# Dealing a layer's setup for later batches over the first attention units

**Profile.** The page is one execution under the profiler, slowest core; times in us unless marked ns, Lnnn a source line. Parts: engine busy times, 40 slices in busy tenths (PEclk is TensorE's granted clock), DMA queues, the critical chain, the costliest instruction groups (busy, mean ns, idle before and its releaser), DMA issues.

```text
span 856.5 us, 15136 instructions
## 1 busy us (share of the span) xinstructions
PE 735.5 (86%) x5021; PEld 418.9 (49%) x5021; DVE 556.4 (65%) x2164; ACT 449.2 (52%) x717; POOL 281.7 (33%) x454
## 2 busy tenths in 40 slices
PE   3682789988888989889998999879999999999995
PEld 2571444433435555545555455545555555546543
DVE  4739456556676676667766766756676667676656
ACT  2211223234445666656746665657665665667663
POOL 7102834566321423323231313122332223131421
PEclk9555555558997989899999989899898989898997
DMA  6898300211265342605233343506152423430073
GB/s 156 161 151 257 133 28 29 74 37 38 64 193 166 88 121 57 173 16 147 77 89 119 87 121 84 149 13 173 54 134 80 117 88 83 143 110 4 25 186 116
DMA packets 96261, 88.74 MB, mean 104 GB/s; under 512 B 8368, under 2 KB 83672, under 8 KB 96184
## 3 DMA queue, kind: packets, MB, share of 16 engines
q1 hardware_dynamic: 91432, 78.05, 35.3%
q0 software_dynamic: 4544, 9.35, 3.3%
q10 hardware_dynamic: 208, 0.38, 0.2%
HBM read 50.18 MB, written 21.32 MB: 83 GB/s over the span
## 4 chain that ended last, share of the span: by engine, by line
PE 66%; DVE 19%; SPq 4%; DMA 3%; ACT 3%; POOL 3%; issue 3%; DVEq 0%; ACTq 0%
PE ov L780 18%; PE aux L748 15%; PE aux L838 10%; PE aux L790 6%; DVE maxes L970 5%; DVE junk L971 3%; PE sc L702 3%; SPq L449 3%; PE aux L795 2%; DMA hid<-in_L_ffn_W 2%; PE sc L703 2%; PE sc L704 2%; DVE xrow L1024 2%; DVE maxes L966 2%; PE aux L818 1%
## 5 line engine op out<-in xcount | busy, mean ns | idle before, releaser
L655 ACT ACTIVATE probs<-sc 128x1024 f32<-128x1024 f32 (+3 forms) x384 | 295.2, 810 | 247.8 <-PE sc L766 246.4
L748 PE MATMUL aux<-kT,qT 32*128 32x512 f32 (+3 forms) x768 | 243.9, 483 | 67.5 <-DVE maxes L971 20.7
L568 POOL TENSOR_SCALAR_AFFINE_SELECT probs<-probs 128x256 f32<-128x256 f32 x256 | 103.2, 407 | 384.7 <-ACT probs L655 381.7
L966 DVE TENSOR_REDUCE maxes<-aux 128x1 f32<-128x512 f32 x256 | 163.4, 684 | 63.8 <-PE aux L748 60.7
L970 DVE TENSOR_REDUCE maxes<-aux 128x1 f32<-128x128 f32 (+2 forms) x384 | 161.1, 420 | 66.8 <-PE aux L748 65.8
L748 PEld LDWEIGHTS aux<-kT,qT 32*128 32x128 f32 x768 | 108.5, 205 | 180.3 <-DVE maxes L971 52.8
L780 PE MATMUL ov<-probs,v 128*32 128x512 f32 (+3 forms) x1536 | 185.5, 558 | 4.1 <-POOL probs L568 3.9
L766 PE MATMUL sc<-qT,kT 32*128 32x512 f32 (+3 forms) x768 | 168.9, 462 | 4.8 <-DMA qT<-mT 4.4
L971 DVE CUSTOM_DVE_ANT_0 junk<-aux,cst 128x128 f32<-128x128 f32 x512 | 140.5, 282 | 14.8 <-PE aux L748 13.7
L593 POOL DMA_INDIRECT ys<-ysb,back x78 | 75.7, 971 | 77.6 <-issue 46.4
L838 PEld LDWEIGHTS aux<-w2b,hid 128*128 128x128 f32 x624 | 76.2, 192 | 40.0 <-DVE maxes L971 25.1
(11 more groups left out here) (117 smaller groups left out, 647.8 us busy)
## 6 DMA issues: line engine op xcount, KB each, us to landing
w1b<-w_scr SPq DMA_DIRECT2D x39, 512.0 KB, 4.2
w2b<-in_L_ffn_W SPq DMA_DIRECT2D x39, 256.0 KB, 3.5
xs<-ysb SPq DMA_DIRECT2D x6, 838.5 KB, 18.1
xrow<-in_L_attn_x SPq DMA_DIRECT2D x8, 512.0 KB, 6.6
kT<-kqh SPq DMA_DIRECT2D x32, 128.0 KB, 2.7
qT<-kqh SPq DMA_DIRECT2D x32, 128.0 KB, 2.6
w_scr<-w1b SPq DMA_DIRECT2D x8, 512.0 KB, 2.7
xsin<-xs SPq DMA_DIRECT2D x9, 387.0 KB
```

The lines of the kernel that those rows point to most:

```text
L568: nc.gpsimd.affine_select(out=block_, in_=block_, compare_op=ALU.is_ge, fill=0.0, base=0, pattern=[[0, 2], [1, P]], channel_multiplier=-1) ...
L655: nc.scalar.activation(probs[:, s % 2, 2 * half:2 * half + 2, 0:cols], pair(part)[:, :, 0:cols], ACT.Exp).then_inc(sc_done, 1)
L748: nc.tensor.matmul(bank(part)[:, 0:cols], qT[n % 3][rows, P * i:P * i + P], kT[n % 3][rows, k0:k0 + cols], start=True, stop=True).then_inc ...
L966: nc.vector.reduce_max(maxes[:, i, slot, h:h + 1], bank(part)[:, 0:cols], axis=AX.X).then_inc(aux_d, 1)
```

**Starting point.**

| | before |
|---|---|
| median time, us | 855.95 |
| profiled execution's own time, us | 858.22 |
| span of its profile, us | 856.5 |
| granted clock, mean | 0.851 |
| busy: PE, DVE, ACT, POOL, us | 735.5, 556.4, 449.2, 281.7 |

**Computes.**

```python
# x: (4, 1024, 128) f32; 16 heads of 8; 8 experts, top 2, inner width 512
xn = _layernorm(x, axis=-1)
# _L0_attn_ref(xn, ...)
qkv = x @ w_qkv
q, k, v = jnp.split(qkv, 3, axis=-1)          # each to (4, 16, 1024, 8)
wei = jnp.einsum('bhqd,bhkd->bhqk', q, k) * scale
wei = softmax(jnp.where(causal, wei, -inf))
out = jnp.einsum('bhqk,bhkd->bhqd', wei, v) ... @ w_proj + b_proj
# _L0_ffn_ref(xn, ...)
logits = xt @ Wg.T
topk_logits, topk_idx = jax.lax.top_k(logits, 2)
w = softmax(topk_logits);  gates = zeros.at[rows, topk_idx].add(w)
h = gelu(einsum('th,ehi->tei', xt, W1) + b1, approximate=False)
o = einsum('tei,eih->teh', h, W2) + b2
y = einsum('te,teh->th', gates, o)
return x + attention + y
```

**Modification.** Only batch 0 is prepared before unit 0, and only value products of its tiles. The setup of the other batches, the split of W1, the clearing of the slots (now 13 transfers, one for each 768 slots, in place of 6) and the routing (cut into 12 pieces) are put into steps of units 0 and 1 by a table. The scatters run from step 10 of unit 1 to step 7 of unit 3. The expert groups lie in units 4 to 14 (11, not 12). The maxima run ahead as one stream with a new number for each step. Norms of batches 1 to 3 go from VectorE to GpSimd. The first relay's query part is issued by ScalarE and the zero rows of the first three are left to the earlier memset. The scratch tiles of the routing lie in other buffers. The products that only keep TensorE busy (`warm`) become, in units without experts, four products of 512 columns in place of three of 128.

```diff
-FFN_UNIT = list(range(3, UNITS - 1))
+EARLY_M = 24
+FFN_UNIT = list(range(4, UNITS - 1))
...
-VG_TILES = [list(range(t, min(t + 3, NT))) for t in range(0, NT, 3)]
+VG_TILES = [[TPB * b + t for t in x] for b in range(B) for x in ((0, 1, 2), (3, 4, 5), (6, 7))]
...
 def setup_parts():
-    parts = [("weights",), ("stats", 0), ("stats", 1), ("norm", 0), ("xt", 0), ("xt", 1)]
+    parts = [("weights",), ("stats", 0), ("norm", 0), ("xt", 0), ("xt", 1)]
     parts += [("qk", 0, j, c) for c in range(2) for j in range(2)]
-    parts += [("relay", n) for n in range(2)] + [("clear",), ("fetch",), ("relay", 2)]
-    parts += [("norm", 1), ("xt", 2), ("stats", 2), ("xt", 3), ("vg", 0), ("norm", 2), ("stats", 3), ("xt", 4), ("vg", 1),
-              ("xt", 5), ("vg", 2), ("norm", 3), ("xt", 6), ("vg", 3), ("xt", 7)]
-    maxima = [("max", 0, m) for m in range(HALF_M)]
-    for r in range(4, len(VG_TILES)):
-        parts += maxima[2 * r - 8:2 * r - 6] + [("vg", r)]
-    parts += [("top_two",)] + maxima[14:] + [("negate", 0, 0), ("prefix",), ("rows", 0, 0), ("slots",)]
-    parts += [("w1", e) for e in range(E)] + [("scatter", t, 0) for t in range(4)]
+    parts += [("fetch", e) for e in range(E)] + [("relay", 0), ("relay", 1)]
+    parts += [("vg", 0), ("stats", 1), ("norm", 1), ("vg", 1), ("vg", 2), ("stats", 2), ("norm", 2)]
+    parts += with_negations(maxima()[:HALF_M]) + [("rows", 0, 0)] + with_negations(maxima()[HALF_M:EARLY_M])
     return parts
+BESIDE = {
+    (0, 0): [("relay", 2), ("w1", 0), ("clear", 0), ("clear", 1)],
+    (0, 1): [("xt", 2), ("w1", 1), ("clear", 2)],
+    (0, 2): [("xt", 3), ("w1", 2), ("w1_out", 0), ("clear", 3)],
+    (0, 3): [("vg", 3), ("w1", 3), ("w1_out", 1), ("clear", 4)],
+    (0, 4): [("vg", 4), ("stats", 3), ("norm", 3), ("w1_out", 2), ("clear", 5)],
...
+    (0, 11): [("vg", 11), ("w1_out", 6), ("clear", 12)],
+    (1, 0): [("route", 0), ("w1_out", 7)],
+    (1, 1): [("route", 1), ("route", 2)],
+    (1, 2): [("route", 3)],
+    (1, 3): [("route", 4), ("gate",), ("prefix",)],
...
+    (1, 9): [("route", 11)],
+}
...
+def counts(n):
+    if n in GROUP_OF:
+        return [3] * NS
+    first = {0: [8, 8, 8], 1: [6, 5, 5], 2: [8, 8, 8]}.get(n, [6, 5, 5])
+    rest = {0: 32, 1: 24, UNITS - 1: 0}.get(n, 32)
+    return first + [rest * (i + 1) // 9 - rest * i // 9 for i in range(9)]
...
-        if nf is not None and s == 7:
+        if nf is not None and s == 8:
             parts.append(("load_rows", nf))
...
-        if n < 2:
-            i = 4 + 30 * n + (5 * s + 1) // 2
-            for x in range(i, 4 + 30 * n + (5 * s + 6) // 2):
-                parts.append(("scatter", x, 0))
+        step = NS * n + s - (NS + 10)
+        if 0 <= step < 22:
+            parts.extend([("scatter", 0, 0)] * (TOPK * NT * (step + 1) // 22 - TOPK * NT * step // 22))
...
+                elif what == "norm" and part[1] > 0:
+                    i = part[1]
+                    pool.wait_ge(rstd_ready, i + 1)
+                    for t in range(TPB * i, TPB * i + TPB):
+                        last_ = nc.gpsimd.tensor_scalar(xn[:, t, :], xn[:, t, :], meanvar[:, t, 0:1], rstd[:, t:t + 1],
+                                                        ALU.subtract, ALU.mult)
...
-                    if (n, s) == (0, 0):
-                        act.wait_ge(slots_ready, 1)
...
-                        for _ in range(WARM):
-                            nc.tensor.matmul(bank(unit)[:, 0:P], ident, upper, start=True, stop=True)
+                        f, moving = GROUP_OF.get(part[1]), xh if part[1] < FFN_UNIT[0] else xsh
+                        for _ in range(WARM if f is not None else DENSE):
+                            if f is None:
+                                nc.tensor.matmul(bank(unit)[:, :], wh[:, 0:P], moving[:, 0:W], start=True, stop=True)
+                            else:
+                                nc.tensor.matmul(bank(unit)[:, 0:P], ident, upper, start=True, stop=True)
```

More of the change, by code:

```diff
@@ L98, in half_of, with maxima, with_negations @@
     return [b for b in blocks_of(f) if (b - FIRST[f]) // 2 == i]
+def maxima():
+    return [("max", n, m) for n in range(UNITS) for m in range(NM)]
+def with_negations(group):
+    return list(group) + [("negate", x[1], int(x[2] == NM - 1)) for x in group if x[2] in (HALF_M - 1, NM - 1)]
 def setup_parts():
[L103 removed]
+    parts = [("weights",), ("stats", 0), ("norm", 0), ("xt", 0), ("xt", 1)]
     parts += [("qk", 0, j, c) for c in range(2) for j in range(2)]
[L105 to L113 removed]
+    parts += [("fetch", e) for e in range(E)] + [("relay", 0), ("relay", 1)]
+    parts += [("vg", 0), ("stats", 1), ("norm", 1), ("vg", 1), ("vg", 2), ("stats", 2), ("norm", 2)]
+    parts += with_negations(maxima()[:HALF_M]) + [("rows", 0, 0)] + with_negations(maxima()[HALF_M:EARLY_M])
+    return parts
+BESIDE = {
+    (0, 0): [("relay", 2), ("w1", 0), ("clear", 0), ("clear", 1)],
[3 rows of a table added]
+    (0, 4): [("vg", 4), ("stats", 3), ("norm", 3), ("w1_out", 2), ("clear", 5)],
[8 rows of a table added]
+    (1, 1): [("route", 1), ("route", 2)],
+    (1, 2): [("route", 3)],
+    (1, 3): [("route", 4), ("gate",), ("prefix",)],
+    (1, 4): [("route", 5)],
+    (1, 5): [("route", 6)],
+    (1, 6): [("route", 7)],
+    (1, 7): [("route", 8)],
+    (1, 8): [("route", 9), ("route", 10)],
+    (1, 9): [("route", 11)],
+}
 def row_phase(n, s, maxima):
@@ L124, in row_phase, with unit_parts @@
     return parts
-def unit_parts(n):
+def counts(n):
[4 more added lines that the diff above has]
+    return first + [rest * (i + 1) // 9 - rest * i // 9 for i in range(9)]
+def unit_parts(n, stream):
     parts, f, nf = [], GROUP_OF.get(n), GROUP_OF.get(n + 1)
[L130 to L133, removed]
+    late_rows = []
     def take(count):
-        group, todo[:] = todo[:count], todo[count:]
-        return group
[L139 to L145, removed]
+        group = with_negations([next(stream) for _ in range(count)])
+        late_rows.extend(("rows",) + x[1:] for x in group if x[0] == "negate")
+        return group
     def late_values():
@@ L157, in unit_parts @@
                 late_values()
-            group = take(12 // len(blocks_of(f)))
-            parts.extend(group + after_maxima(group))
+            parts.extend(take(12 // len(blocks_of(f))))
         if f + 1 < NGRP:
@@ L162, in unit_parts @@
     subs = [(b, u) for b in blocks_of(f) for u in range(BK // P)] if f is not None else []
-    full_array = ("rows_in", "turn", "columns", "project", "qk", "down", "hidden")
+    full_array = ("rows_in", "turn", "columns", "project", "qk", "down", "hidden", "xt", "vg")
     step_of = (2, 3, 4, 5, 7, 8) if len(subs) == 6 else range(2, 2 + len(subs))
@@ L166, in unit_parts @@
     for s in range(NS):
[L167 to L170, removed]
+        due, late_rows[:] = list(late_rows), []
+        group = take(counts(n)[s])
         if not any(x[0] in full_array for x in parts[here:]):
@@ L173, in unit_parts @@
         here = len(parts)
-        parts.extend(row_phase(n, s, group[:4]))
-        parts.extend(group[4:] + after_maxima(group))
+        only = [x for x in group if x[0] == "max"]
+        parts.extend(row_phase(n, s, only[:4]))
+        parts.extend(x for x in group if x not in only[:4])
         if s == 0 and f is None:
@@ L179, in unit_parts @@
             parts.append(("values", n, s - 1))
[L180 to L185, removed]
+        parts.extend(due)
+        parts.extend(BESIDE.get((n, s), []))
         if s == 1 and n > 0:
@@ L224, in unit_parts @@
                 parts.append(("store", b))
+    parts.extend(late_rows)
     return parts
 def schedule():
-    parts = setup_parts()
+    parts, stream = setup_parts(), iter(maxima()[EARLY_M:])
     for n in range(UNITS):
-        parts += unit_parts(n)
+        parts += unit_parts(n, stream)
     n = UNITS - 1
@@ L275, in both, with relays @@
     return max(table["scores", n, s, half] for half in range(2)) + 1
+def relays(n):
+    return 16 * (6 + 7 * (n // 3))
 def wait(eng, sem, value):
@@ L339, in layer_kernel @@
         w1b = [sb(f"w1b{i}", [P, 2, I], F32R) for i in range(GB)]
-        w2b = [sb(f"w2b{i}", [P, CH, C]) for i in range(GB)]
+        w2all = sb("w2all", [P, GB, CH, C])
+        w2b = [w2all[:, i] for i in range(GB)]
         bias = [sb(f"bias{i}", [P, CH + C]) for i in range(GB)]
@@ L352, in layer_kernel @@
               xl[:, :].bitcast(F32).rearrange("p (t c) -> p t c", c=C)]
-        tmp = probs[:, :, :, :].rearrange("p a b w -> p (a b w)")
+        tmp = w2all[:, :, :, :].rearrange("p a b c -> p (a b c)")
         def gtile(i):
             return tmp[:, i * NT * E:(i + 1) * NT * E].rearrange("p (t e) -> p t e", e=E)
-        logits, eq, first1, rest, first2, slotv, ebc = (gtile(i) for i in range(7))
-        scan = [tmp[:, 2048 + 512 * i:2048 + 8 * 52 + 512 * i].rearrange("p (t e) -> p t e", e=E) for i in range(2)]
-        tmp2 = tmp[:, 3072:4096]
```

(77 more changed lines are left out.)

70 lines of the change are left out of this document (16 added, 54 removed), and 6 rows, old and new, of the table BESIDE.

**Outcome.** Slower: a run takes 0.96% more time than it did.

The change makes the kernel slightly slower: 868.31 us (median of 34 runs) against 858.08 us (34 runs of the kernel before), a ratio of 1.0096 with a 95% interval of 1.0075 to 1.0116. Medians here are over all runs of a kernel, while a ratio leaves out runs more than 1.5% above the fastest of their kernel, so the two do not divide exactly. The single times of the kernel after spread more than those of before: 858.61 to 882.84 us, against 853.24 to 864.66. The two profiles of one kernel turn out to be worth comparing (see the last unit).

What follows compares the result with a forecast made beforehand. The prediction took setup ahead of the first exponential, and TensorE at half clock in unit 0, as limits. 856 - 37 - 6 - 3 + 8 + 14 + 2 = 834 us, drawn to 827 by a possible clock rise; range 802 to 847.

Steps and rivals of the forecast that it cites:

- The start, 37 us: Ahead of unit 0: most setup leaves the chain, so the first exponential comes near 49 us, not 86.2; 37 us less.
- Units 0 and 1, 9 us shorter together: Unit 0: fewer maxima and warm-up products, 78 us, 6 less; unit 1: routing on VectorE but fewer maxima, 3 less.
- The hope that the clock would rise early in unit 0: Wide warm-up products and denser unit 0 lift its clock: some 25 us less, chance about one in three.
- Unit 2, 8 us longer for eight maxima and the scatters: Unit 2: eight more maxima and three scatters a step of 0.97 us on GpSimd; 8 us more, about 48.
- Unit 3, 6 us shorter without experts: Unit 3: without its expert blocks it falls from about 46 to 40 us.
- The last unit, 2 us longer for sixteen maxima: Last unit: it gets sixteen maxima, priced at 2 us more.
- Experts in eleven units, 20 us over units 4 to 14: Eleven units instead of twelve hold expert blocks, each 6 us of TensorE: 0.3 block more per unit, 20 us.
- the whole term of +14: Moving the expert blocks: 20 us more in eleven units, unit 3 falling from about 46 to 40; +14 us.
- The way to the other side: Strongest slower case: unit 0 at half clock takes some 100 us, not 78, and scatters hold two more units; 867 us.

Runs made afterwards that it cites:

- first profile: The kernel after, unchanged, profiled in a run of 877.45 us, far from its median of 868.31 us.
- second profile: The kernel after, unchanged, profiled once more in a run of 868.53 us; its stages are read from this profile.

**Why the prediction was wrong.**

The prediction was 827 us in a range of 802 to 847, with 834 as its plain sum; the kernel took 868.31 us, 1.0% more than before and not 3% less. The main cause is that two receiving stages were priced by a count of what they get; these steps of the sum failed by 12 and 11 us. It priced sixteen row maxima (small products that VectorE then reduces) in the last unit at 2 us, and they cost 9 to 14: that unit took 39.9 and 44.9 us in two profiles, and 30.6 with the maxima taken out of it. And it took 6 us off unit 3, which lost its expert blocks but got scatters: the unit became 5.2 us longer instead, 52.4 us, and 41.9 once 56 of the 64 scatters were left out. With those scatters left out and the maxima levelled (spread evenly over the steps of earlier units, none in the last), the dealt kernel took 833.2 us, a ratio to before of 0.9742 (0.9641 to 0.9843) and near the plain sum of 834. As 56 scatters are missing from it, that shows what the two things take together at most, and is no kernel that could be had.

By stages, the measured changes are -34.0, -11.4, +11.6, +5.2, +24.6 and +14.3 us, in the order of the terms below. They add up to the 10.3 us between the two spans; the forecast ones add up to -22.

**The start, 37 us: right.** The prediction put the first exponential near 49 us. It came at 52.3, which is 34 us earlier than before.

**Units 0 and 1, 9 us shorter together: right in sum, within the spread.** 73.5 and 53.4 us became 61.8 and 53.7, 11.4 us less, all of it in unit 0. But unit 0 took 69.6 us in the first profile of the same kernel, and 66.8 in the kernel before with only the experts moved, which does not touch it: some 7 us of this term come and go with the execution. The prediction had put the end of unit 0 at 170 us from a window with a round edge; by the last exponential it was 159.8. That did no harm here. The hope that the clock would rise early in unit 0, which drew 834 down to 827, did not come true: 0.63, after 0.55.

**Unit 2, 8 us longer for eight maxima and the scatters: 11.6.** With the maxima levelled it took 47.4 us, with 56 scatters left out 49.1, and with both 40.2 at the full clock.

**Unit 3, 6 us shorter without experts: 5.2 longer.** This is the first of the steps that failed, an 11 us miss in one unit. The prediction took a unit without experts at 40 us, and that is what it takes when nothing else lies in it: with the experts alone moved to units 4 to 14, unit 3 took 38.7 us, and the kernel 861.25 us (4 runs) beside 859.42. But in the kernel after, the scatters run through the first eight steps of unit 3 as well, which the prediction had only charged to unit 2. The timeline of unit 3 around step 8, TensorE and then GpSimd (start, us, instruction, then the idle time before it and its releaser):

```profile
261.43 0.44 PE L818 MATMUL sc<-qT,kT 32*128 32x384 f32 x2
263.98 1.07 PE L832 MATMUL ov<-probs,v 128*32 128x512 f32 x8 [2.11 <-POOL probs L616]
264.98 1.59 PE L844 MATMUL aux<-xh,wh 128*128 128x512 f32 x4
266.50 0.79 PE L800 MATMUL aux<-kT,qT 32*128 32x512 f32 x1
...
260.93 0.96 POOL L609 DMA_INDIRECT xs<-xrow,posi  x1 [0.30 <-issue]
262.19 0.95 POOL L609 DMA_INDIRECT xs<-xrow,posi  x1 [0.30 <-ACT probs L707]
263.15 1.48 POOL L616 TENSOR_SCALAR_AFFINE_SELECT probs<-probs 128x256 f32<-128x256 f32 x4
```

A scatter comes every 1.26 us, so three fill 3.8 us, more than the 2.3 to 3.3 us of steps 5 to 7. GpSimd falls behind, the mask of the next diagonal block stands behind the scatters, and the value products wait 2.11 us for it. Right after, a maximum of 512 columns takes 0.79 us, the low clock's duration, where 0.50 is usual. Steps 10 and 11 then took 5.9 and 5.5 us (timed by the starts of their second exponentials). With 56 of the 64 scatters left out they took 3.0 and 3.9, unit 3 took 41.9 us at a granted clock of 1.00, and the whole kernel 853.83.

This is the later part of the loss. The first steps of unit 3, with six, five and five maxima, lay at the lower level too: steps 1 to 3 took 16.4 us together, and 11.8 at the full clock without the scatters. In every profile of the dealt kernel that has all the scatters unit 3 ran at 0.71 to 0.82, and at 1.00 in both that lack them. How the scatters bring the clock down in the first steps, where TensorE waited at most 0.65 us at a time, is not shown.

**The last unit, 2 us longer for sixteen maxima: 17.9, or 14.3 with the shorter tail.** The second step that failed, a miss of 12 us. No scatter lies there, and no part of the dealt setup. The wide warm-up products do, and with them, but without its maxima, the unit took 30.6 us at the full clock. The two profiles of the kernel after show the same sixteen maxima at both levels of the clock. Steps 1 to 3 took 5.9 us together before the change, 11.8 in the first profile, at the full clock, and 17.2 in the second, nearly all of it at the lower level. The second profile from 812 us (start, us), and the window 815 to 831 of it, with PE busy 15.44 us of 16.00 at a clock of 0.50:

```profile
812.50 0.49 PE L800 MATMUL aux<-kT,qT 32*128 32x512 f32 x1
...
818.08 0.79 PE L800 MATMUL aux<-kT,qT 32*128 32x512 f32 x1
```

```profile
815.00:831.00 16.00, 15.44 (x63) 6.52 (x67) 11.28 (x43) 3.43 (x7) 2.03 (x5) 0.50 1.03 252
```

So the larger part of the cost is no matter of the clock. The maxima are work for TensorE and VectorE in steps that had none (VectorE was busy 30.69 us in this unit, after 17.41), and TensorE waits for VectorE to read them out. Their rows must also be copied before step 4, whose scores waited 2.65 us for that transfer in the first profile (1.36 in the second); the prediction left this wait out. The second profile, with the low clock, adds 5 us.

That the maxima are the cause is shown by the kernel before with nothing else of the change in it: sixteen of 768 maxima moved from unit 14 into the first three steps of unit 15 took the kernel from 858.93 to 867.89 us (ratio 1.0077, 1.0039 to 1.0114), and that unit from 27.0 to 40.7 us as its clock went from 1.00 to 0.75. In such a step most products (scores and maxima) use 32 of the array's 128 rows. The Trainium skill, "TensorE: Matmul & The Clock Gate", in Part 1 on the clock gate, says that "the default state is throttled, and activity releases the throttle". The trace agrees with the two levels. It does not show that this sentence is enough: PE is busy 97% of the stretch above and stays at the lower level, while before the change the first steps of this unit had it busy 94% at the full clock.

What brings the clock down is not settled. Right ahead of the fall in the last unit TensorE had waited 0.54 and 0.16 us for VectorE to read out maxima, and was busy 2.20 of 3.00 us (812 to 815). But the same products with waits as long kept the full clock in the first profile, and in unit 3 without the scatters. The transfers of the last unit are not it either: the DMA share was 1.21 at the full clock in the first profile (829 to 840 us), and 1.03 in the stretch above. Full-array products in more steps of units 1 to 3 gained nothing (868.58 us), nor did the old form of the warm-up products (866.86 us).

**Experts in eleven units, 20 us over units 4 to 14: 24.6, near it by luck.** The price was 6 us a block. With the experts alone moved, units 5 to 14 took 10.5 us more for their three blocks more, 3.5 us a block, and units 4 to 14 took 10.8. As unit 3 became 8.5 us shorter, the whole term of +14 was 2.3 there. In the kernel after, units 5 to 14 took 16.0 us more. Unit 4 took 8.6 more though it has three blocks as before: its first expert product waits 2.3 us (5.4 in the first profile), and its clock is 0.79 and not 0.93. With the maxima levelled and 56 scatters left out, that wait was 0.3 us, the clock 0.89 and unit 4 took 47.0 us, and units 4 to 14 no more than with the experts alone moved (522.2 us after 523.9). So what they lost beyond the move came with the other two, by a way that was not followed up.

**The way to the other side** named unit 0 at the half clock and scatters that hold two units, 867 us. The number is near the measured one, but half by luck: unit 0 was no longer than forecast, the scatters did hold unit 3, and the last unit wasn't in it.

**What would have set it right.** Moving the maxima back ahead is no free repair either: with the stream levelled and the row copies in their old places, the kernel took 859.2 us (ratio 1.0013, 0.9953 to 1.0073). The last unit fell to 30.6 us, but units 0 and 1, which run at a clock of 0.52 and 0.66 there, paid 14 and 11 us for the 24 maxima that they took over.

**What to carry to other kernels.**

When work is dealt over later stages, price it by what the stage becomes, not by its count. Sixteen small products priced at 2 us cost 9 us even at the full clock, since they crowded three steps, kept VectorE busy and held up the row copy that the fourth step needs; where the clock fell as well they cost 14. For each receiving step, add up every engine and compare with the step's own length: three scatters of 1.26 us don't fit a step of 3.3 us when masks that TensorE waits for stand in the same queue. A last stage that runs at the full clock is a dear place to put work. And before a loss is put down to the clock, look for the same stage at the other level: two profiles of one kernel were enough to tell them apart here.

**What the runs showed of the hardware.**

TensorE was granted 1.2 GHz in a stretch where it was busy 97% of the time, with products that use a quarter of the rows beside full-array warm-up products (815 to 831 us of the kernel after, second profile). In the kernel before, the first steps of the same unit, without those maxima, ran at a clock of 1.00 with PE busy 17.91 of 19.00 us. The same three crowded steps took 11.8 us at the full clock and 17.2 nearly all at the lower level, so half the clock made them some 1.46 times as long, not twice. The times of one kernel go with its granted clock: of the runs of the kernel after, the fastest (858.61 us) had a mean clock of 0.870 and the slowest (882.84) of 0.829, 24 us apart, where the 34 runs of the kernel before in the same comparison stay within 12. An indirect transfer kept GpSimd busy for 0.96 us, and the next one started 1.26 us after it.
